# The W stage of an adaLN + routed-FFN kernel: half the input rows of four blocks first, smaller first transfers over two queues, LoRA factors issued earlier

## What was changed

The W stage's pieces come in another order: for blocks 0 to 3, piece 0 of each block, then piece 1 of each, and so on (16 pieces), each block in accumulators of its own (blocks 2 and 3 in single banks that are free then); blocks 4 to 7 follow one after the other as before. PT is cut into five parts, of 2, 2, 4, 4 and 4 columns; the first two go out on ScalarE's queue, the others behind W pieces 1, 3 and 5. W piece 0 is sent in two halves, with a semaphore each. Six warm-up matmuls instead of nine. The bias goes out behind piece 7 instead of 4. ScalarE issues the LoRA factors (8 of B, 2 of A) once two W pieces are multiplied, instead of after block 0's copy.

```diff
-    NPT = 4
+    PT_PARTS = [(0, 2), (2, 4), (4, 8), (8, 12), (12, 16)]
+    NPT = len(PT_PARTS)
+    OPEN = NWB // 2
+    ORDER = [(blk, part) for part in range(NWH) for blk in range(OPEN)] + [
+        (blk, part) for blk in range(OPEN, NWB) for part in range(NWH)]
+    DONE = [max(n for n in range(NWP) if ORDER[n][0] == blk) + 1 for blk in range(NWB)]
...
-        WARM_UP = 9
+        WARM_UP = 6
...
+        def w_banks(blk):
+
+            if blk == 2:
+                return [(bank_e, 4, 1), (bank_h, 5, 1)]
+            if blk == 3:
+                return [(bank_r, 6, 1), (bank_l, 7, 1)]
+            return [(bank_out[blk % 2], 2 * blk, 2)]
+
+        M_LOTS = [sum(len(w_banks(b)) for b in range(blk + 1)) for blk in range(NWB)]
...
-                sp.dma_start(w_ring[:, n % WRING, :, :], W[n // NWH, n % NWH]).then_inc(d_w[n % WRING], 16)
+                blk, part = ORDER[n]
+                if n == 0:
+                    sp.dma_start(w_ring[:, 0, 0:WO // 2, :], W[blk, part, :, 0:WO // 2, :]).then_inc(d_w_first, 16)
+                    sp.dma_start(w_ring[:, 0, WO // 2:WO, :], W[blk, part, :, WO // 2:WO, :]).then_inc(d_w[0], 16)
+                else:
+                    sp.dma_start(w_ring[:, n % WRING, :, :], W[blk, part]).then_inc(d_w[n % WRING], 16)
...
             for n in range(NWP):
-                if n < NPT:
-                    part = slice(n * C // NPT, (n + 1) * C // NPT)
-                    sp.dma_start(pt[:, part, :], PT[:, part, :]).then_inc(d_pt[n], 16)
                 load_w(n)
-                if n == NPT:
+                if n in (1, 3, 5):
+                    k = 2 + n // 2
+                    c0, c1 = PT_PARTS[k]
+                    sp.dma_start(pt[:, c0:c1, :], PT[:, c0:c1, :]).then_inc(d_pt[k], 16)
+                if n == 7:
                     sp.dma_start(bias_sb[:, :], bias).then_inc(d_bias, 16)
...
         def _(act):
 
+            for k in range(2):
+                c0, c1 = PT_PARTS[k]
+                act.dma_start(pt[:, c0:c1, :], PT[:, c0:c1, :]).then_inc(d_pt[k], 16)
             act.dma_start(slots[:, :], slot_of).then_inc(d_slots, 16)
...
             def m_block(n):
 
-                act.wait_ge(t_w, NWH * (n + 1))
-                copy(m_hi[:, 2 * n:2 * n + 2, :], bank_out[n % 2][:, :, 0:ER], a_m)
-                for i in range(2):
-                    copy(ext[i][:, 2 * n:2 * n + 2, 0:E], bank_out[n % 2][:, :, ER:PN], a_m)
+                act.wait_ge(t_w, DONE[n])
+                for bank, c, k in w_banks(n):
+                    sums = bank[:, :, 0:PN] if k == 2 else bank[:, 0:PN].unsqueeze(1)
+                    copy(m_hi[:, c:c + k, :], sums[:, :, 0:ER], a_m)
+                    for i in range(2):
+                        copy(ext[i][:, c:c + k, 0:E], sums[:, :, ER:PN], a_m)
...
             for n in range(NWB):
-                if n == 1:
+                if n == 0:
+                    act.wait_ge(t_w, 2)
                     for b in range(NB):
                         act.dma_start(lb[:, b, :, :].rearrange("p c r -> p (c r)"),
...
             def w_piece(n):
 
-                blk, half = divmod(n, NWH)
-                pe.wait_ge(d_w[n % WRING], 16 * (n // WRING + 1))
-                if half == 0 and blk >= 2:
-                    pe.wait_ge(v_m, blk - 1)
-                for i in range(2):
-                    for o in range(WO):
-                        k = half * WO + o
-                        if blk == 0 and i == 0 and k % (C // NPT) == 0:
-                            pe.wait_ge(d_pt[k // (C // NPT)], 16)
-                        last = mm(bank_out[blk % 2][:, i, 0:PN], w_ring[:, n % WRING, o, i * P:(i + 1) * P],
-                                  pt[:, k, :], start=(k == 0), stop=(k == C - 1))
+                blk, part = ORDER[n]
+                if part == 0 and blk >= OPEN:
+                    pe.wait_ge(v_m, M_LOTS[blk - OPEN if blk < OPEN + 2 else blk - 2])
+                halves = ((0, WO // 2), (WO // 2, WO)) if n == 0 else ((0, WO),)
+                for o0, o1 in halves:
+                    if o1 == WO:
+                        pe.wait_ge(d_w[n % WRING], 16 * (n // WRING + 1))
+                    else:
+                        pe.wait_ge(d_w_first, 16)
+                    for i in range(2):
+                        bank = w_banks(blk)[i][0][:, 0:PN] if len(w_banks(blk)) == 2 else w_banks(blk)[0][0][:, i, 0:PN]
+                        for o in range(o0, o1):
+                            k = part * WO + o
+                            for p in range(NPT):
+                                if blk == 0 and i == 0 and k == PT_PARTS[p][0]:
+                                    pe.wait_ge(d_pt[p], 16)
+                            last = mm(bank, w_ring[:, n % WRING, o, i * P:(i + 1) * P],
+                                      pt[:, k, :], start=(k == 0), stop=(k == C - 1))
                 last.then_inc(t_w, 1)
 
             pe.wait_ge(g_lb, 1)
+            pe.wait_ge(v_m, M_LOTS[OPEN - 1])
```

More of the change, by code:

```diff
@@ L149, in adaln_ffn @@
         d_pt = [sem(f"d_pt{i}") for i in range(NPT)]
+        d_w_first = sem("d_w_first")
         d_w = [sem(f"d_w{i}") for i in range(WRING)]
@@ L384, in m_block @@
             def m_block(n):
-                dve.wait_ge(a_m, 3 * (n + 1))
-                sub(m_lo[:, 2 * n:2 * n + 2, :], bank_out[n % 2][:, :, 0:ER], m_hi[:, 2 * n:2 * n + 2, :], v_m)
+                for i, (bank, c, k) in enumerate(w_banks(n)):
+                    sums = bank[:, :, 0:PN] if k == 2 else bank[:, 0:PN].unsqueeze(1)
+                    dve.wait_ge(a_m, 3 * (M_LOTS[n] - len(w_banks(n)) + i + 1))
+                    sub(m_lo[:, c:c + k, :], sums[:, :, 0:ER], m_hi[:, c:c + k, :], v_m)
             dve.memset(warm[:, :], 0.0).then_inc(v_warm, 1)
@@ L391, in _ @@
             for c in range(C):
-                if c % (C // NPT) == 0:
-                    dve.wait_ge(d_pt[c // (C // NPT)], 16)
+                for k in range(NPT):
+                    if c == PT_PARTS[k][0]:
+                        dve.wait_ge(d_pt[k], 16)
                 if c == 0:
@@ L543, in out_pair @@
                 if u == 0 and j < 2:
-                    pe.wait_ge(v_m, NWB)
+                    pe.wait_ge(v_m, M_LOTS[-1])
                 else:
@@ L571, in _ @@
                         if u == 0 and c % 2 == 0:
-                            pe.wait_ge(a_m, 3 * (c // 2 + 1))
+                            pe.wait_ge(a_m, 3 * M_LOTS[c // 2])
                         last = mm(bank_e[g * GROUP:(g + 1) * GROUP, 0:nt], ext[u % 2][:, c, :], x_pair(u, c // 2)[:, c % 2, :],
```

## What the kernel has to compute

```python
def cond(x, W, b, lora_As, lora_Bs, slot):          # x: 8 x 512 x 2048, W: 2048 x 2048
    base = einsum('bti,oi->bto', x, W) + b
    h = einsum('bti,bir->btr', x, lora_As[slot])     # rank 16, one of 32 slots per batch entry
    return base + einsum('btr,bro->bto', h, lora_Bs[slot]) * 2
def ffn(y, route_w, A, Bw):                          # 8 experts, rank 16, top-1
    logits = einsum('bsd,ed->bse', y, route_w)
    top, idx = top_k(logits, 1)
    w = one_hot(idx, 8) * top
    h = einsum('bsd,erd->bser', y, A)
    return einsum('bser,eor->bso', w[..., None] * h, Bw) * 1
out = x + ffn(cond(x, ...), route_w, A, Bw)
```

## Where the time went without the edit

| what | before |
|---|---|
| median of 3 runs | 305.13 us (304.80 to 305.32) |
| profiled execution, span | 302.6 us |
| TensorE matmul busy | 295.9 us (98%) |
| VectorE busy | 193.1 us (64%) |
| ScalarE busy | 99.0 us (33%) |
| matmuls of the W stage (L508) | 512, 60.6 us busy |
| bytes moved over the span | 88.44 MB, mean 292 GB/s |

### Profiler output for the unedited kernel

The page is one execution under the profiler, slowest core; times in us unless marked ns, Lnnn a source line. Parts: engine busy times, 40 slices in busy tenths (PEclk is TensorE's granted clock), DMA queues, the critical chain, the costliest instruction groups (busy, mean ns, idle before and its releaser), DMA issues.

```text
span 302.6 us, 4629 instructions
## 1 busy us (share of the span) xinstructions
PE 295.9 (98%) x1857; PEld 233.5 (77%) x1857; DVE 193.1 (64%) x258; ACT 99.0 (33%) x147; POOL 11.0 (4%) x37
## 2 busy tenths in 40 slices
PE   7899999999999999999999999999999999999994
PEld 4899999997675885788488758866884787787994
DVE  0160000242894997498579839984985796698775
ACT  0020000223874332534253433424342533322410
POOL 6000300000100000000000000000000000000000
PEclk9999999999999999999999999999999999999999
DMA  7999999999920067739946991998399569536468
GB/s 245 400 404 394 415 412 411 414 417 418 421 107 2 25 252 259 298 133 388 418 172 237 417 405 54 379 395 337 118 377 417 202 220 406 208 151 266 178 218 299
DMA packets 20790, 88.44 MB, mean 292 GB/s; under 512 B 2210, under 2 KB 8354, under 8 KB 12962
## 3 DMA queue, kind: packets, MB, share of 16 engines
q1 hardware_dynamic: 18464, 86.06, 72.4%
q10 hardware_dynamic: 2306, 2.10, 2.0%
HBM read 54.60 MB, written 33.55 MB: 291 GB/s over the span
## 4 chain that ended last, share of the span: by engine, by line
PE 92%; DMA 3%; DVE 3%; SPq 1%; issue 0%
PE bank_out L508 18%; PE bank_h L588 11%; PE bank_h L590 10%; PE bank_h L589 10%; PE bank_e L573 9%; PE bank_out L555 9%; PE bank_out L557 9%; PE bank_out L556 9%; DMA w_ring<-W 3%; DVE x_ring L465 2%; PE bank_l L521 1%; PE bank_r L615 1%; PE bank_l L598 1%; PE bank_h L608 1%; PE bank_h L610 1%; PE bank_h L609 1%
## 5 line engine op out<-in xcount | busy, mean ns | idle before, releaser
L382 DVE TENSOR_TENSOR x_lo<-x_ring,x_hi 128x1024 fp32r<-128x1024 f32 (+1 forms) x72 | 78.9, 1106 | 41.1 <-ACT x_hi L309 41.1
L309 ACT ACTIVATE x_hi<-x_ring 128x1024 fp32r<-128x1024 f32 (+1 forms) x72 | 69.2, 966 | 85.8 <-PE bank_h L590 85.8
L465 DVE TENSOR_TENSOR x_ring<-bank_out,x_ring 128x1024 f32<-128x1024 f32 (+1 forms) x72 | 79.2, 1102 | 1.4 <-PE bank_out L557 1.1
L508 PE MATMUL bank_out<-pt,w_ring 128*128 128x136 f32 x512 | 60.6, 280 | 1.4 <-DMA w_ring<-W 1.4
L508 PEld LDWEIGHTS bank_out<-pt,w_ring 128*128 128x128 f32 x512 | 59.7, 190 | 2.8 <-DMA w_ring<-W 2.5
L588 PE MATMUL bank_h<-x_hi,m_hi 128*128 128x512 f32 (+1 forms) x144 | 55.1, 383 | 0.0
L555 PE MATMUL bank_out<-wh_hi,bw_hi 128*128 128x512 f32 (+1 forms) x144 | 54.6, 379 | 0.0
L590 PE MATMUL bank_h<-x_hi,m_lo 128*128 128x512 f32 (+1 forms) x144 | 53.3, 370 | 0.0
L556 PE MATMUL bank_out<-wh_lo,bw_hi 128*128 128x512 f32 (+1 forms) x144 | 53.2, 369 | 0.0
L557 PE MATMUL bank_out<-wh_hi,bw_lo 128*128 128x512 f32 (+1 forms) x144 | 53.2, 369 | 0.0
L589 PE MATMUL bank_h<-x_lo,m_hi 128*128 128x512 f32 (+1 forms) x144 | 53.1, 369 | 0.0
(11 more groups left out here) (77 smaller groups left out, 130.1 us busy)
## 6 DMA issues: line engine op xcount, KB each, us to landing
x_ring<-xT SPq DMA_DIRECT2D x32, 1024.0 KB, 9.0
outT<-x_ring SPq DMA_DIRECT2D x28, 1024.0 KB, 5.3
w_ring<-W SPq DMA_DIRECT2D x32, 512.0 KB, 9.0
outT<-x_ring SPq DMA_DIRECT2D x16, 256.0 KB, 2.4
pt<-PT SPq DMA_DIRECT2D x4, 272.0 KB, 5.8
x_ring<-loraB ACTq DMA_DIRECT2D x8, 128.0 KB, 10.6
la<-loraA ACTq DMA_DIRECT2D x8, 128.0 KB, 14.3
x_ring<-BwT SPq DMA_DIRECT2D x1, 1024.0 KB, 10.4
```

What stands on the lines that cost most here:

```text
L309: act.activation(out, in_, ACT.Copy).then_inc(done, 1)
L382: dve.tensor_tensor(out, a, b, ALU.subtract).then_inc(done, 1)
L465: dve.tensor_tensor(x, out_banks(u, j), x, ALU.add).then_inc(v_out, 1)
L508: last = mm(bank_out[blk % 2][:, i, 0:PN], w_ring[:, n % WRING, o, i * P:(i + 1) * P], pt[:, k, :], start=(k == 0), stop=(k == C - 1))
```

## Expected

TensorE was taken to bound the kernel (busy 98%), with transfers the limit before 12.57 us. An unhindered start at 5.8 to 6.3 us instead of 6.96 us was taken as 0.85 us saved: 304.3 us, range 303.4 to 305.3 us.

## Timing with the edit

Run time stayed within half a per cent, down by 0.41%.

| | before | after |
|---|---|---|
| median time | 304.9 us (304.25 to 305.32) | 303.7 us (303.37 to 303.83) |
| ratio | | 0.9959, 95% interval 0.9946 to 0.9973 |
| same kernel beside before on another chip | 304.47 us | 303.66 us, ratio 0.9977 (0.9965 to 0.9989) |
| profiled execution, span | 302.6 us | 301.8 us |
| start of the product behind piece 19, that execution | 44.18 us | 43.42 us |

A forecast was written before the change was run, and what follows sets the result against it.

The forecast's parts named there:

- The later waits for free banks: In the W stage: later bank waits have whole pieces of slack, so the gain should reach the end; no size given.
- the prediction's mechanism: Opening of the W stage: transfers are the limit; spreading PT's second three quarters over eight pieces saves 0.85 us.
- the unhindered start: Start of TensorE's W pieces had nothing waited: 6.96 us before the change, 5.8 to 6.3 us after it.
- The third, fifth and seventh pieces: Pieces 2, 4 and 6 of W in the opening: landings near 9.7, 13.3 and 17.3 us.
- the bytes needed plus 0.5 MB: Transfers in the opening: a transfer lands some 0.5 MB behind the total the chip has moved.
- The sum: Opening of W: landings of pieces 2, 4 and 6, minus 1.87 us per piece before them; 0.85 us saved.
- the rival with a half share for the factors: Opening: factors take half the transfer rate, W gets about 200 GB/s, pieces 5 to 8 late, about 306.2 us; slower 0.10.
- They should take little from W: LoRA factors sent at about 9 us among the W pieces: some 60 to 80 GB/s, so little taken from W.

## Afterwards

### Why the prediction was right in its result, and where it failed

**The limit and the path.** The prediction said that the stage of W is held up only before 12.57 us, that transfers are the limit there, and that what TensorE wins there reaches the end. That held. In the profiled executions the product behind the 20th piece of W began at 43.42 us instead of 44.18 us, and the rest took 258.4 us in both. In all eleven traces of this study that rest is 258.4 to 258.7 us. The later waits for free banks cost nothing, as was said: between piece 8 at 21.08 us and that product no wait is left, twelve pieces in 22.34 us, 1.86 us each.

**The main cause.** The kernel is faster because the fourth piece of W no longer stands behind the whole of PT, so TensorE's unbroken run through W begins sooner: in effect at 6.3 us instead of 7.0 us in the two profiled executions. In the old order the fourth piece sets that start. It landed at 12.53 us and TensorE began it at 12.57 us, and with the small first transfers put into the old order alone still at 12.42 us, which moved the product behind the 20th piece by no more than 0.15 us (44.03 us). With the new order and PT spread, and the opening left as it was, the binding piece was the third, at 9.65 us, and that product began at 43.11 us; the kernel took 303.90 us against 304.48 us before, with 0.35 us of this in the median span. This is the prediction's mechanism. It accounts for what lies inside the span, 0.4 us of the median; the 0.45 us outside it are not explained by it. The small first transfers bring the third piece in earlier (8.95 to 9.54 us in five traces, against 9.59 to 9.64 us in three without them). In the old order they gave 303.94 us against 304.61 us, about half of it outside the span. Both together, with the LoRA factors issued after four pieces of W, gave 303.08 and 303.13 us against 304.48 and 304.61 us. On one chip the order is worth 0.8 us on top of the small first transfers (303.13 against 303.94 us); the other way round it is 0.3 to 0.8 us, not clear of the noise.

**The size, and luck.** 0.85 us were forecast, 304.3 us. Measured were 1.2 us (303.7 against 304.9 us) and, on another chip, 0.8 us (303.66 against 304.47 us). That this agrees is in part luck, twice. First, the whole 0.85 us were to come in the stage of W. The median span fell by only 0.4 us, from 302.3 to 301.9 us; the rest lies outside the span, where the prediction had no term. Second, the unhindered start was put at 5.8 to 6.3 us and was 6.3 us, but by another piece. The third, fifth and seventh pieces were to land near 9.7, 13.3 and 17.3 us; they landed at 8.95, 12.26 and 16.15 us, and alone would have allowed a start at 4.8 to 5.2 us. (The prediction's own terms, the bytes needed plus 0.5 MB at 0.39 MB per us, give about 9.5, 12.9 and 16.4 us; it does not say where its later times come from.) The binding one was the ninth piece, piece 8, which landed at 21.03 us. The sum never looked at it; only the rival with a half share for the factors named pieces 5 to 8 as late.

**The step that failed.** "They should take little from W", of the LoRA factors sent out at about 9 us. Their rate was read well: 0.74 MB between 10 and 21 us is 67 GB/s, with 60 to 80 forecast. What it costs was not worked out. With some 400 GB/s in all, 335 GB/s are left for W and PT, and piece 8 needs everything ahead of it in the queue too: nine pieces and all of PT are 5.8 MB, the factors' 0.74 MB came on top, about 1.8 us of transfer time. The landing of piece 8 shows it: 21.03 and 20.50 us in the two traces of the changed kernel, 18.78 and 18.36 us with the factors after four pieces, 18.53 us after eight. In the first of these traces the late landing came out as a wait of 0.7 us at piece 8 (21.08 us), and without the small first transfers at piece 7 (19.85 us). With the factors after four pieces 0.28 MB of them moved in that stretch, no wait was left, and the median span fell from 301.9 us to 301.35 and 301.25 us, the median time by 0.6 us (on different chips, but the kernel before has a median span of 302.3 us on each); the ratios to the kernel before differ by only 0.25 us and their intervals overlap. After eight pieces the factors came too late for the product that needs them (TensorE waited 0.9 us) and the time rose to 304.36 us. The strongest way to the other side, a half share for the factors and 306.2 us, did not come about: in the stretch with the wait they had 0.74 of 4.40 MB, 17%. The Trainium skill says under "DMA: Bandwidth & Descriptors", section "Queues, rings and completion order", that each DMA engine takes turns between the queues by whole packets. No run here shows what one turn takes. If it took one packet as the profile counts them, 0.93 KB on ScalarE's queue and 2.96 KB on SyncE's in that stretch, equal turns would give 0.93 / 3.89 = 24%, an estimate for two queues that are never empty, against the measured 17%.

**What the sum had no term for.** The time of a run exceeds its span by 2.2 to 2.3 us in the median of the kernel before (1.8 to 3.1 us) and by 1.80 us in the changed one, nearly always 1.75 to 1.85 us. That is 0.45 us, a third to a half of the gain, and the trace doesn't show it. Each half of the change alone gave 1.87 to 1.94 us, an unused semaphore in the kernel before 2.10 us. So it goes with the opening's order, transfers and warm-up; which of them, and by what mechanism, stays open.

The second thing without a term is TensorE's own pace in the opening. In some executions its first matmuls of W begin 0.23 us apart instead of 0.12 us: none in the first trace of the changed kernel, some 20 in the second, about ten in each of the two with the factors after four pieces, none with them after eight. In the second trace this held TensorE up more than the transfers did: the third piece had landed at 8.96 us and began at 11.05 us, and the product behind the 20th piece came at 44.41 us, later than before the change. All stretches of ten or more such matmuls are in kernels with six warm-up matmuls and a pause of 0.4 to 1.0 us behind them; of the five traces with nine, one has about five such matmuls and the others at most two. No run kept nine warm-up matmuls with the small first transfers, so whether the shorter warm-up costs this is open, and with it how much the change could have gained.

### What to carry to other kernels

When transfers hold up the opening, write down for every piece the bytes queued ahead of it, from both queues, against the time at which the engine wants it, and go on until the ring is a full round ahead: the binding piece may be the first one of the second round. A load that is moved forward is paid by whoever shares the transfer engines at that moment; issue it late enough to miss the lean stretch and early enough for its first use (here after eight pieces was too late, by 1.2 us; that four are better than two the landings show, and the times only suggest). Read the landing of each piece beside the start of its matmuls: a late start can be a late piece or a slow engine, and a merged row of the timeline hides waits of 0.1 us. Where a single execution's opening moves by a microsecond, compare many spans, with their scatter and not the medians alone, and let the trace say only where.

### What the runs showed of the hardware

- The landing of the first pieces varies from execution to execution by some tenths: with the same transfers ahead of it, piece 2 landed at 8.95, 8.96, 9.12, 9.41 and 9.54 us in five traces.
- TensorE's first matmuls of W can run at half their usual pace, 0.23 us from start to start instead of 0.12 us, in rows whose granted clock is 1.00. In one trace this lasted from 4.93 to 9.6 us, behind a pause of 1.0 us. The traces do not show what halves it. The spans of that kernel's twelve runs on the chip lie between 301.3 and 303.1 us, with a mean granted clock of 0.998 or more in all of them.
- Two queues together moved no more than one: 4.40 to 4.51 MB in 11 us, about 400 to 410 GB/s, whatever the split.
- The part of the time outside the span is not a constant: 1.8 to 3.1 us in the kernel before, 1.75 to 1.88 us in nearly all runs of the kernels with both halves of the change.
